# Expert routing of three sequences inside the last attention groups, masks and weights expanded by DMA, one block

## The chip, the cores and the metric

The kernel runs on one core of a Trainium2 chip. The metric is device time in microseconds for one launch. The core's engines are TensorE (PE; its weight loads are shown apart as PEld), VectorE (DVE), ScalarE (ACT), GpSimd (POOL) and SyncE (SP, which here only issues DMAs). They run side by side and wait for each other through semaphores.

## What is computed

A transformer layer over x of shape (4, 1024, 256): local attention with a residual and a layer norm, and then a mixture-of-experts feed-forward network with a residual and a layer norm. All is float32.

```python
q, k, v = x @ Wq, x @ Wk, x @ Wv      # 16 heads, 4 kv heads, HD 128, windows of 64
out = softmax(mask(q k^T / sqrt(128))) @ v @ Wo   # each window sees itself and the one before
x1 = layernorm(x + out)
gate_logits = x1 @ gate_w.T                       # 8 experts
topw, sel = top_k(gate_logits, 2)
topw = softmax(topw, axis=1)                      # axis 1 is the sequence, not the two choices
for e in range(8):
    c = sum(where(sel == e, topw, 0))
    lo_up   = 2 * (x1 @ up_A[e].T   @ up_B[e].T)      # rank 16
    lo_gate = 2 * (x1 @ gate_A[e].T @ gate_B[e].T)
    h = silu(x1 @ w_up.T + lo_up) * (x1 @ w_gate.T + lo_gate)
    mixed += c * h
    lora  += 2 * ((c * h) @ down_A[e].T @ down_B[e].T)
y = layernorm(x1 + mixed @ w_down.T + lora)
```

The softmax of the two chosen logits runs over the 1024 tokens of a sequence. So no weight of a sequence is known before the logits of its last token.

## The kernel before

Every float32 product is made of three fp32r matmuls: each operand is split into a high part (`HI`, a copy by ACT) and a low part (`LO`, a subtraction `lo_part` by DVE), and `product` (line 96) multiplies HI·HI, HI·LO and LO·HI.

**Attention phase.** The 4096 tokens are worked in `NG` = 16 groups of 256. A group has four heads' steps g = 0..3. In each step PE turns the probabilities (`transpose_prob`, line 494), makes scores for the next step (483), projects q for the step after that, multiplies with v (`head_out`) and with Wo (`project_out`). The layer norm of a group and its gate logits (`transpose_x1` line 529, `gate_logits` line 537) are made during the next group. Groups 0, 14 and 15 are written out, the others are a loop.

**Expert phase.** The tokens are worked in `NG2` = 8 groups of 512, each with `HC` = 6 units j = 0..5 of the hidden size. In a unit PE does `base` (up and gate, with the first expert's low rank), `down_low_rank` and `down` of the unit before, and `delta` (the difference from the first to the second expert, added onto the same two banks). Between `base` and `delta` ACT makes a silu and DVE a `gate` product (line 1417); after `delta` come silu, `gate`, `scale` (1425), `mix` (1434), the high part (1340) and the low part (`part_lo_of`, 1387), which `down_low_rank` of this unit waits for.

**Routing.** `select` (lines 188 to 198, DVE) picks the top two of 26 token tiles inside group 14, and of the last 6 tiles at the start of the expert phase. There the sequence softmax is made too: maximum per tile, a turn on PE (1199), a spread of the maxima by a matmul with ones (1190), Exp on ACT (1380), a sum, a spread (1287), a reciprocal. For each group of 512 tokens POOL then widens masks and weights to 128 columns (`widen_masks` 1090, `widen_weights` 1097), PE turns them (`turn_mask_tiles`, line 106: 8 matmuls in unit 1; `turn_weights`, line 1157: 8 in unit 3), and ACT copies them to SBUF as rows over the 128 partitions (`copy_masks` 1309/1310, `copy_weights` 1315).

**Order.** The order on each engine is the order in which the code is written, in one function for each engine. The two phases are two `nc.Block`s, the second starting when all engines have left the first. Between them, in order: the last head's output, its Wo products (24 matmuls for head step 2, 24 for step 3, both after the last `head_out`), the first low-rank products (12), the turning of masks, the last group's layer norm, turning and logits, and then in the second block selection, softmax and weights, and only then `delta(0, 0)`.

**DMAs** are all issued by SP, in program order, so that one which waits holds back those behind it.

## Time and profile before

| | |
|---|---|
| median of 3 runs | 1210.1 us (1209.6 to 1210.33) |
| the profiled execution, its own time | 1212.84 us |
| its span, first to last instruction | 1211.0 us |
| PE busy | 1176.1 us (97%) |
| DVE, ACT, POOL busy | 862.9, 634.3, 86.9 us |
| mean granted TensorE clock | 0.989 of full |

The profile is of one execution, on the same core. Times in it are microseconds from the span's start. A row of the timeline gives start, length, engine, line, operation, what is written `<-` what is read, the shapes and the count of merged instructions, and in brackets the idle time of the engine before it and who ended it. The length of a merged PE row reaches past the start of the next row, since matmuls overlap; differences of starts are the better measure.

### The profile page before, as it was taken

To read this page: it belongs to the slowest core of one execution; us is meant where nothing else is said; L and a number is where in the kernel's file an instruction comes from. 1 tells how busy PE (TensorE), PEld (TensorE's weight loads), DVE (VectorE), ACT (ScalarE), POOL (GpSimd) and SP (SyncE) were. 2 spreads that over 40 slices of the span, in tenths; PEclk is the share of its full clock that TensorE was granted. 3 is DMA by queue.
4 is the path that set the end of the run, shared out by engine and by line. 5 is a ranking of instruction groups with operands and counts; after the bars stand their busy time and mean duration, and the time that the engine had idled before them with its cause. 6 is when DMAs were issued, how large, how long until landed. Compare 5 with 4: busy or idle time off the path is not lost. (4 is left out here: it accounts for less than half of the span.)

```text
span 1211.0 us, 24330 instructions
## 1 busy us (share of the span) xinstructions
PE 1176.1 (97%) x8389; PEld 1094.6 (90%) x8389; DVE 862.9 (71%) x2590; ACT 634.3 (52%) x1809; POOL 86.9 (7%) x111
## 2 busy tenths in 40 slices
PE   6999999999999999999999999799999999999996
PEld 6999999999999999999999998588888888888884
DVE  5776676676766766766766886767777787777776
ACT  5765665665655656656656665433333343343321
POOL 3000000000000000000000000211111211011000
PEclk9999999999999999999999999799999999999998
DMA  4131101101001001001001001100101011010001
GB/s 166 44 125 36 35 0 35 35 0 35 26 8 35 26 9 35 26 9 35 26 9 35 18 10 44 53 18 19 35 18 35 19 35 52 17 35 18 18 18 35
DMA packets 35258, 38.89 MB, mean 32 GB/s; under 512 B 2064, under 2 KB 30864, under 8 KB 35216
## 3 DMA queue, kind: packets, MB, share of 16 engines
q1 hardware_dynamic: 35216, 38.35, 9.7%
q8 instruction: 23, 0.38, 0.1%
q14 instruction: 19, 0.16, 0.0%
HBM read 25.76 MB, written 12.58 MB: 32 GB/s over the span
## 5 line engine op out<-in xcount | busy, mean ns | idle before, releaser
L617 ACT ACTIVATE attn_prob<-attn_neg_s,attn_neg_max 128x128 f32<-128x128 f32 x512 | 198.8, 390 | 117.8 <-DVE attn_neg_max L762 117.8
L96 PE MATMUL bank<-x1t_in,split_area 128*128 128x256 f32 x1920 | 247.3, 284 | 9.2 <-DVE split_area L738 7.7
L96 PEld LDWEIGHTS bank<-x1t_in,split_area 128*128 128x128 f32 x1920 | 234.3, 190 | 9.8 <-issue 9.6
L96 PE MATMUL bank<-attn_wo_sb,attn_o_sb 128*128 128x256 f32 x1536 | 192.1, 281 | 0.0
L96 PEld LDWEIGHTS bank<-attn_wo_sb,attn_o_sb 128*128 128x128 f32 x1536 | 183.8, 189 | 0.1
L738 DVE TENSOR_TENSOR turned<-bank,turned 128x512 fp32r<-128x512 f32 x128 | 82.4, 686 | 100.8 <-ACT turned L603 100.7
L1340 ACT ACTIVATE ffn_parts<-raw 128x512 fp32r<-128x512 f32 (+1 forms) x96 | 60.7, 632 | 169.8 <-DVE raw L1434 116.2
L603 ACT ACTIVATE turned<-bank 128x512 fp32r<-128x512 f32 x128 | 69.8, 594 | 131.1 <-PE bank L494 130.8
L483 PE MATMUL bank<-attn_kt,attn_q_sb 128*128 128x128 f32 x1024 | 126.3, 277 | 0.7 <-ACT attn_q_sb L625 0.7
L483 PEld LDWEIGHTS bank<-attn_kt,attn_q_sb 128*128 128x128 f32 x1024 | 120.6, 193 | 1.1 <-ACT attn_q_sb L625 0.9
L1330 ACT ACTIVATE raw<-bank 128x512 f32<-128x512 f32 (+1 forms) x96 | 57.1, 595 | 92.5 <-PE bank L96 92.5
L1387 DVE TENSOR_TENSOR ffn_parts<-raw,ffn_parts 128x512 fp32r<-128x512 f32 (+1 forms) x96 | 67.3, 701 | 52.7 <-ACT ffn_parts L1340 52.7
L96 PE MATMUL bank<-turned,attn_v_sb 128*128 128x256 f32 x768 | 102.4, 282 | 0.8 <-DVE turned L738 0.8
L1417 DVE TENSOR_TENSOR raw<-raw,bank 128x512 f32<-128x512 f32 (+1 forms) x96 | 65.7, 685 | 45.9 <-ACT raw L1330 43.9
L96 PEld LDWEIGHTS bank<-turned,attn_v_sb 128*128 128x128 f32 x768 | 96.1, 190 | 1.1 <-DVE turned L738 1.1
L617 ACT ACTIVATION_READ_ACCUMULATOR attn_prob<-attn_neg_s,attn_neg_max 128x1 f32 x512 | 96.4, 188 | 0.0
L771 DVE RECIPROCAL attn_row_inv<-attn_row_sum 128x4 f32<-128x4 f32 x128 | 22.7, 177 | 98.9 <-ACT attn_prob L617 98.9
L774 DVE TENSOR_TENSOR attn_prob<-attn_prob,attn_row_inv 128x512 f32<-128x512 f32 x128 | 88.8, 693 | 4.4
L762 DVE CUSTOM_DVE_ANT_0 attn_neg_s<-bank,attn_mask 128x128 f32<-128x128 f32 x384 | 86.5, 286 | 0.5 <-issue 0.5
L738 DVE TENSOR_TENSOR attn_o_sb<-bank,attn_o_sb 128x512 fp32r<-128x512 f32 x128 | 82.6, 686 | 3.6 <-ACT attn_o_sb L634 0.5
L96 PE MATMUL bank<-turned,split_area 128*128 128x512 f32 x312 | 81.6, 398 | 0.5 <-PEq L291 0.5
L96 PE MATMUL bank<-ffn_x1t,split_area 128*128 128x512 f32 x312 | 79.7, 391 | 0.0
(158 smaller groups left out, 1799.8 us busy)
## 6 DMA issues: line engine op xcount, KB each, us to landing
attn_xt_raw<-x_t SPq DMA_DIRECT2D x16, 256.0 KB, 2.7
attn_x_res<-x SPq DMA_DIRECT2D x16, 256.0 KB, 2.9
x_dram<-x_cur SPq DMA_DIRECT2D x16, 256.0 KB, 3.0
x1t_dram<-x1t_cur SPq DMA_DIRECT2D x16, 256.0 KB, 2.1
x1t_in<-x1t_dram SPq DMA_DIRECT2D x8, 512.0 KB, 3.8
ffn_x_res<-x_dram SPq DMA_DIRECT2D x8, 512.0 KB, 3.9
out<-ffn_summed SPq DMA_DIRECT2D x7, 512.0 KB, 3.2
raw<-wq SPq DMA_DIRECT2D x4, 512.0 KB, 8.5
```

Source lines behind the costliest of these rows:

```text
L96: last = eng.matmul(out, stationary(a, c), moving(b, c), start=start and m == 0, stop=stop and m == n - 1, skip_group_check=True)
L483: last = pe.matmul(sp[b][:, t * P:(t + 1) * P], q_sb[:, w, 2 * pair:2 * pair + 2, :], kt[:, g, w * WIN:w * WIN + 2 * WIN], start=True, sto ...
L603: act.activation(pt_sb[:, HI, 2 * b:2 * b + 2, :].rearrange("p w n -> p (w n)"), po[b][:, :], ACT.Copy).then_inc(pt_hi, 1)
L617: last = act.activation(out, src, ACT.Exp, bias=neg_max[:, n:n + 1], scale=-1.0, accum_out=row_sum[:, n:n + 1])
L738: return dve.tensor_tensor(out, src, hi.bitcast(F32), ALU.subtract)
L762: last = dve.tensor_tensor_reduce(out=neg_s[:, n, :], in0=sp[b][:, t * P:(t + 1) * P], in1=m[:, :], scale=-SCALE, scalar=BIG, op0=ALU.add, ...
L771: dve.reciprocal(row_inv[:, 4 * b:4 * b + 4], row_sum[:, 4 * b:4 * b + 4]).then_inc(inv_done, 1)
L774: dve.tensor_tensor(tiles, tiles, row_inv[:, 4 * b:4 * b + 4].unsqueeze(2).to_broadcast([P, 4, P]), ALU.mult).then_inc(prob_ready, 1)
L1330: act.activation(gated[rows_of(j), k, :], sums(j)[0], ACT.Silu).then_inc(silu_done, 1)
L1340: act.activation(parts[rows, j % 2, k, HI, :], (gated, mixed_sb)[k][rows, 0, :], ACT.Copy).then_inc(part_hi, 1)
L1387: return dve.tensor_tensor(out_, src, hi.bitcast(F32), ALU.subtract)
L1417: dve.tensor_tensor(gated[rows, k, :], gated[rows, k, :], sums(j)[1], ALU.mult).then_inc(gate_done, 1)
```

## The change

The change does five things.

- **Routing in two sets.** `weight_set` holds the state of a softmax over some sequences. The set `early` has sequences 0 to 2 (`AHEAD` = 3) and runs inside attention groups 14 and 15. The set `late` has sequence 3 and runs inside units of expert groups 0 and 1; its `select` stands behind units 1 and 2 of group 0.
- **Masks and weights by DMA.** PE turns the compact mask of a sequence (one matmul for each of its sequences) and the weights (one matmul), ACT copies them, SP stores them to DRAM, and for each 512 tokens SP loads them back with every row repeated over 16 or 128 partitions. `widen_*`, `turn_mask_tiles`, `turn_weights`, `copy_masks` and `copy_weights` are gone.
- **The seam.** Both phases share one block. `project_out` of head step 2 now stands ahead of the last `head_out`; the last step's attention tiles use banks 0 and 1 (`head_banks`); the first low-rank products stand ahead of the last `project_out`; the last group's layer norm, turning and logits are done inside unit 0 of expert group 0.
- **Weight splits on POOL.** The low parts of up, gate and down (`pool_splits`: 1280, 1280, 128, 128 and 1536 elements per partition) move from DVE to POOL. The first two are given to POOL in step 2 of group 15.
- **Places.** Wo's buffer is reused for the turned x1, `parts` and the rows. A one-column Silu stands ahead of the expert phase on ACT.

```diff
+def turn_masks(pe, w, out, mask_tok, ident_bf):
+    for b in range(w.batches):
+        tiles = slice((w.first + b) * TPB, (w.first + b + 1) * TPB)
+        last = pe.matmul(out[:, b * P:(b + 1) * P], mask_tok[:, tiles, :, :].rearrange("p t k e -> p (t k e)"),
+                         ident_bf[:, :], start=True, stop=True)
+    last.then_inc(w.masks_turned, 1)
...
+def turn_max(pe, w, out, ident):
+    pe.wait_ge(w.step, 1)
+    pe.transpose(out[0:w.rows, 0:P], w.max[:, :, :].rearrange("p k b -> p (k b)"), ident[:, :]).then_inc(w.max_turned, 1)
...
+def exponents(act, w):
+    act.wait_ge(w.step, 4)
+    act.activation(w.top, w.top, ACT.Exp).then_inc(w.exp_done, 1)
+def tile_sum(dve, w):
+    dve.wait_ge(w.exp_done, 1)
+    dve.tensor_reduce(w.sum[:, :, :], w.top, AX.X, ALU.add).then_inc(w.step, 1)
...
@@ SP, end of the attention phase @@
-                sp_.wait_ge(keep.x1t_stored, 16 * (NG - 1))
+            store_masks(sp_, early, keep.masks_dram)
+            sp_.wait_ge(keep.x1t_stored, 16 * (NG - 2))
             sp_.wait_ge(q_done, 8 * NG)
             sp_.dma_start(keep.x1t_in[:, :, :], x1t_dram...)
+            sp_.wait_ge(early.masks_stored, 16 * AHEAD)
+            sp_.wait_ge(wo_done, 4 * (NG - 1) + 2)
+            for k in range(2):
+                sp_.dma_start(keep.rows[0][:, k, :], keep.mask_groups(k, 0)).then_inc(keep.masks_loaded, 16)
+            store_x1t(NG - 2)
+            store_weights(sp_, early, keep.weight_dram)
+            sp_.wait_ge(early.weight_stored, 16 * 2)
+            sp_.dma_start(keep.rows[0][:, 2:4, :], keep.weight_groups(0)).then_inc(keep.weight_loaded, 16)
@@ POOL @@
+            for n, (out, src) in enumerate(experts.pool_splits):
+                pool.wait_ge(pool_hi, n + 1)
+                pool.tensor_tensor(out(LO), src, out(HI).bitcast(F32), ALU.subtract).then_inc(pool_lo, 1)
@@ PE, attention group @@
+                    if last and g == 3:
+                        pe.wait_ge(max_done, 8 * NG)
+                        spread_sum(pe, early, sp[0], keep.ones)
+                        gate_logits(i - 1)
+                        project_out(i, g - 1)
+                        turn_weight(pe, early, sp[1], ident)
                     head_out(i, g)
...
-                project_out(NG - 1, KV - 1)
                 pe.wait_ge(keep.x1t_lo, 2)
...
+            project_out(NG - 1, KV - 1)
@@ DVE, attention group @@
+                    if last and g == 3:
+                        weights_of(dve, early, sp[0])
                     prob_lo(i, g)
+                    if last and g == 3:
+                        for c in range(DC):
+                            dve.wait_ge(keep.x1t_hi, c + 1)
+                            lo_part(x1t_first[:, LO, c, :], keep.x1t_in[:, c, :], x1t_first[:, HI, c, :])...
+                        copy_logits(i - 1)
@@ SP, expert phase @@
+            def load_masks(n, p):
+                need(sp_, y_read, 2 * n - 2)
+                sp_.wait_ge(second_ready, n)
...
+                for k in range(2):
+                    sp_.dma_start(rows[p][:, k, :], keep.mask_groups(k, n)).then_inc(masks_loaded, 16)
+            def load_weights(n, p):
+                sp_.wait_ge(scale_done, 2 * HC * n - 2 * HC + 1)
+                sp_.dma_start(rows[p][:, 2:4, :], keep.weight_groups(n)).then_inc(weight_loaded, 16)
@@ PE, expert group @@
-                            if j == 3:
-                                turn_weights(n + 1, pair[0])
-                            elif j == 1:
-                                turn_masks(n + 1)
+                    if first and j == 0:
+                        keep.last_x1_turn()
+                        keep.last_logits()
+                    if first and j == 3:
+                        pe.wait_ge(gate_done, 2 * u)
+                        turn_max(pe, late, pair[0][0], ident)
+                    if first and j == HC - 1:
+                        pe.wait_ge(gate_done, 2 * u)
+                        spread_max(pe, late, pair[0][0], ones)
+                    if second and j == 1:
+                        pe.wait_ge(gate_done, 2 * u)
+                        spread_sum(pe, late, pair[0][0], ones)
+                    if second and j == 3:
+                        pe.wait_ge(gate_done, 2 * u)
+                        turn_masks(pe, late, pair[0][0], mask_tok, ident_bf)
+                        turn_weight(pe, late, pair[0][1], ident)
@@ ACT, expert group @@
+                    if first and j == HC - 1:
+                        exponents(act, late)
@@ DVE, expert group, behind the last step of a unit @@
+                    if first and j in (1, 2):
+                        select(dve, keep, routed_steps, j - 1, EARLY, NT)
+                    if first and j == 2:
+                        tile_max(dve, late)
```

The next rows show the order of instructions on TensorE at the seam, from the last turning of probabilities to the low-rank product of unit 0. `attn_o_sb` is a head's output and `turned` the turned x1 and probabilities. Before:

```order
L494 MATMUL bank<-ident,attn_prob 128x128 x8
L96 MATMUL bank<-turned,attn_v_sb 128x256 x12
L537 MATMUL bank<-attn_gate_sb,x1t_cur 128x8 x4
L96 MATMUL bank<-attn_wo_sb,attn_o_sb 128x256 x48
L96 MATMUL bank<-turned,split_area 128x512 x12
L106 MATMUL bank<-ident_bf,raw 128x128 x8
L529 MATMUL bank<-ident,x_cur 128x128 x4
L537 MATMUL bank<-attn_gate_sb,x1t_cur 128x8 x4
L291 UNCONDITIONAL_BRANCH
L1147 UNCONDITIONAL_BRANCH
L96 MATMUL bank<-turned,split_area 128x512 x6
```

And now, where line 620 turns the probabilities, 659 and 667 are the old 529 and 537, and `wo_area` holds Wo as well as the first turned x1:

```order
L620 MATMUL bank<-ident,attn_prob 128x128 x8
L249 MATMUL bank<-attn_early_sum,ones 128x6
L667 MATMUL bank<-attn_gate_sb,x1t_cur 128x8 x4
L96 MATMUL bank<-wo_area,attn_o_sb 128x256 x24
L255 MATMUL bank<-ident,attn_early_weight 48x128
L96 MATMUL bank<-turned,attn_v_sb 128x256 x12
L96 MATMUL bank<-wo_area,split_area 128x512 x12
L96 MATMUL bank<-wo_area,attn_o_sb 128x256 x24
L1308 UNCONDITIONAL_BRANCH
L96 MATMUL bank<-wo_area,split_area 128x512 x6
```

Half of the 48 Wo matmuls moved ahead of the product with v, and the turning and the logits of the last group moved out of this stretch, behind unit 0's base.

The next rows show VectorE in unit 2 to 3 of expert group 0, from the unit's last low part to the next unit's `gate`. Before:

```order
L1434 TENSOR_TENSOR raw<-raw 128x512
L1387 TENSOR_TENSOR ffn_parts<-raw,ffn_parts 128x512
L1417 TENSOR_TENSOR raw<-raw,bank 128x512
L1425 TENSOR_TENSOR raw<-raw 128x512
L1387 TENSOR_TENSOR ffn_parts<-raw,ffn_parts 128x512
```

And now, where 1534 is the low part, 1566 the `gate` and 260 the tile maximum that TensorE's line 231 turns:

```order
L1534 TENSOR_TENSOR wo_area<-raw,wo_area 128x512
L179 SCALAR_TENSOR_TENSOR logits<-chosen,logits 128x48
L181 TENSOR_REDUCE top<-logits 128x6
L182 TENSOR_TENSOR same<-logits,top 128x48
L183 TENSOR_TENSOR same<-same,order 128x48
L184 TENSOR_REDUCE key<-same 128x6
L185 TENSOR_TENSOR chosen<-same,key 128x48
L187 TENSOR_SCALAR mask_tok<-chosen 128x6x8
L188 TENSOR_TENSOR same<-chosen 128x48
L189 TENSOR_SCALAR mask_tok<-same 128x6x8
L260 TENSOR_REDUCE ffn_late_max<-top 128x2
L1566 TENSOR_TENSOR raw<-raw,bank 128x512
```

Ten small operations now stand between them. The last piece is ScalarE from the end of expert group 0 to the first silu of group 1 (lines 1479 silu, 1489 high part, 278 Exp):

```order
L1479 ACTIVATE raw<-bank 64x512
L1489 ACTIVATE wo_area<-raw 64x512
L278 ACT_TABLE_LOAD
L278 ACTIVATE top<-top 128x2x8
L1479 ACT_TABLE_LOAD
L1479 ACTIVATE raw<-bank 128x512
```

Before, the two activations at either end stood next to each other; an Exp and two table loads are now between them.

## Rows read from the trace of the kernel before

**Rows 1.** Columns: window, us, busy PE, PEld, DVE, ACT, POOL, clock, DMA.
```profile
741.64:777.57 35.93, 28.00 (x145) 22.49 (x146) 24.63 (x56) 15.00 (x24) 5.96 (x7) 0.77 0.21 67
785.00:1190.00 405.00, 403.42 (x2106) 340.85 (x2104) 304.75 (x516) 150.86 (x258) 54.95 (x52) 1.00 0.08 27
```
**Rows 2.** Timeline of PE in attention group 15, at full clock.
```profile
720.75 2.99 PE L96 MATMUL bank<-attn_wo_sb,attn_o_sb 128*128 128x256 f32 x24
723.59 1.03 PE L494 MATMUL bank<-ident,attn_prob 128*128 128x128 f32 x8
```
**Rows 3.** Timeline of PE at the seam's two ends.
```profile
741.64 1.23 PE L494 MATMUL bank<-ident,attn_prob 128*128 128x128 f32 x8 [0.91 <-DVE attn_o_sb L738]
...
777.57 1.62 PE L96 MATMUL bank<-turned,split_area 128*128 128x512 f32 x6
```
**Rows 4.** Timeline of an expert group's unit 1: PE, then DVE.
```profile
994.59 0.62 PE L106 MATMUL bank<-ident_bf,ffn_mask_wide 128*128 128x128 bf16 x8
995.02 1.92 PE L96 MATMUL bank<-ffn_parts,split_area 128*128 128x512 f32 x6
996.78 1.57 PE L96 MATMUL bank<-split_area,ffn_y_parts 128*128 128x256 f32 x12
...
995.24 0.69 DVE L1387 TENSOR_TENSOR ffn_parts<-raw,ffn_parts 128x512 fp32r<-128x512 f32 x1 [0.70 <-ACT ffn_parts L1340]
```
**Rows 5.** The same group's unit 3: PE, then DVE.
```profile
1012.71 0.85 PE L96 MATMUL bank<-ffn_z_first,gt_b_sb 128*128 128x512 f32 x3
1013.40 1.04 PE L1157 MATMUL bank<-ident,ffn_c_wide 128*128 128x128 f32 x8
1014.19 1.63 PE L96 MATMUL bank<-ffn_parts,split_area 128*128 128x512 f32 x6
1016.36 0.86 PE L96 MATMUL bank<-ffn_z_delta,up_b_sb 128*128 128x512 f32 x3
...
1014.90 0.69 DVE L1417 TENSOR_TENSOR raw<-raw,bank 128x512 f32<-128x512 f32 x1
```
**Rows 6.** POOL and DVE at one time, in unit 0.
```profile
991.97 1.29 POOL L1121 TENSOR_TENSOR raw<-raw 128x512 f32<-128x512 f32 x1 [17.22 <-DVE raw L1449]
...
992.52 1.29 DVE L1425 TENSOR_TENSOR raw<-raw 128x512 f32<-128x512 f32 x1
```
**Rows 7.** Expert group 0, units 2 and 3: a step of `select`, a low part, PE.
```profile
760.50 0.20 DVE L193 TENSOR_REDUCE key<-same 128x6 f32<-128x48 f32 x1
...
797.69 0.69 DVE L1387 TENSOR_TENSOR ffn_parts<-raw,ffn_parts 128x512 fp32r<-128x512 f32 x1 [0.70 <-ACT ffn_parts L1340]
...
798.85 1.03 PE L1157 MATMUL bank<-ident,ffn_c_wide 128*128 128x128 f32 x8
```
**Rows 8.** ACT around its table load and between groups 0 and 1, then PE.
```profile
771.59 1.28 ACT L1330 ACT_TABLE_LOAD   x1
...
824.26 0.63 ACT L1340 ACTIVATE ffn_parts<-raw 64x512 fp32r<-64x512 f32 x1 [2.18 <-DVE raw L1434]
826.14 0.60 ACT L1330 ACTIVATE raw<-bank 128x512 f32<-128x512 f32 x1 [1.25 <-PE bank L96]
...
827.51 0.53 PEld L96 LDWEIGHTS bank<-ffn_z_delta,up_b_sb 128*128 128x128 f32 x3 [0.24 <-DVE raw L1417]
```
**Rows 9.** Two waits of PE early in the kernel.
```profile
23.11 2.97 PE L96 MATMUL bank<-x1t_in,split_area 128*128 128x256 f32 x24 [1.52 <-DVE attn_v_sb L738]
35.61 1.23 PE L494 MATMUL bank<-ident,attn_prob 128*128 128x128 f32 x8 [2.52 <-DVE attn_o_sb L738]
```
**Rows 10.** Windows of one microsecond, behind those waits and at the seam.
```profile
24.00:25.00 1.00, 1.00 (x11) 1.00 (x10) 0.96 (x3) 1.00 (x2) 0.00 (x0) 1.00 0.00 0
38.00:39.00 1.00, 1.00 (x7) 1.00 (x6) 1.00 (x8) 0.00 (x0) 0.00 (x0) 0.50 0.00 0
744.00:745.00 1.00, 1.00 (x6) 1.00 (x6) 0.54 (x2) 0.66 (x1) 0.00 (x0) 0.50 0.45 98
```
**Rows 11.** The page, part 6: a load of the turned x1.
```profile
x1t_in<-x1t_dram SPq DMA_DIRECT2D x8, 512.0 KB, 3.8
```

More of the change, by code:

```diff
@@ new lines, in spread_max, with spread_sum, turn_weight @@
+def spread_max(pe, w, out, ones):
+    pe.wait_ge(w.step, 3)
+    pe.matmul(out[:, 0:w.rows], ones[0:w.rows, :], w.diag[:, :], start=True, stop=True).then_inc(w.max_spread, 1)
+def spread_sum(pe, w, out, ones):
+    pe.wait_ge(w.step, 5)
+    pe.matmul(out[:, 0:w.rows], ones[:, :], w.sum[:, :, :].rearrange("p k b -> p (k b)"), start=True,
+              stop=True).then_inc(w.sum_spread, 1)
+def turn_weight(pe, w, out, ident):
+    pe.wait_ge(w.weight_ready, 1)
+    pe.transpose(out[0:2 * w.per_slot, 0:P], w.weight[:, :, :].rearrange("p k t -> p (k t)"),
+                 ident[:, :]).then_inc(w.weight_turned, 1)
@@ new lines, in _, with then_wait @@
+        @block.gpsimd
+        def _(pool):
+            def then_wait(instruction, count):
+                instruction.then_inc(filled, 1)
+                pool.wait_ge(filled, count)
+            then_wait(pool.memset(ident[:, :], 0.0), 1)
+            pool.affine_select(out=ident[:, :], in_=ident[:, :], compare_op=ALU.not_equal, fill=1.0,
+                               base=0, pattern=[[-1, P]], channel_multiplier=1).then_inc(ident_ready, 1)
+            pool.wait_ge(ident_ready, 1)
+            then_wait(pool.memset(mask[:, :], 0.0), 2)
+            then_wait(pool.memset(mask_first[:, :], 0.0), 3)
+            then_wait(pool.memset(mask_table[:, :, :], 0.0), 4)
+            n = 4
+            for half in range(2):
+                rows = slice(half * WIN, (half + 1) * WIN)
+                n += 1
+                then_wait(pool.affine_select(
+                    out=mask[rows, 0:WIN], in_=mask[rows, 0:WIN], compare_op=ALU.is_gt, fill=NEG, base=0,
+                    pattern=[[1, WIN]], channel_multiplier=-1), n)
+                for m in (mask, mask_first):
@@ L589, in _ @@
[L589 to L609 removed]
+                        out=m[rows, WIN:P], in_=m[rows, WIN:P], compare_op=ALU.is_ge, fill=NEG, base=0,
@@ new lines, in _ @@
+                        pattern=[[-1, WIN]], channel_multiplier=1), n)
+                table = mask_table[rows, :, :]
+                n += 1
+                then_wait(pool.affine_select(
+                    out=table, in_=table, compare_op=ALU.is_gt, fill=NEG, base=0,
+                    pattern=[[0, NG], [1, WIN]], channel_multiplier=-1), n)
+            first = mask_table[:, :, :].rearrange("p (b g) k -> p b g k", b=B)[:, :, 0, :]
+            pool.memset(first, NEG).then_inc(masks_ready, 1)
@@ new lines, in norm_apply, with copy_logits @@
+            def norm_apply(i):
+                dve.wait_ge(rstd_ready, i + 1)
+                need(dve, x1_stored, 16 * i)
+                need(dve, x1t_done, i)
+                for t in range(TT):
+                    last = dve.tensor_scalar(x1_cur[:, t, :], summed[:, t, :], mean_var[:, t, 0:1],
+                                             rstd[:, t:t + 1], ALU.subtract, ALU.mult)
+                last.then_inc(x1_ready, 1)
+            def copy_logits(i):
+                dve.wait_ge(logit_done, i + 1)
+                dve.tensor_copy(logits[:, bass.ds(i * (TT * E), TT * E)], mp[:, 0:TT * E]).then_inc(logit_copied, 1)
```

2111 lines of the change are left out of this document (1059 added, 1052 removed).

## Prediction, written before the changed kernel ran

> **What bounds the kernel now.** I read the busy time by stretch first, then the timelines of PE, DVE, ACT and POOL where PE is not full, then the granted clock by microsecond.
>
> In the long stretch of the expert phase PE is busy 403.42 of 405.00 us at full clock [rows 1]; the attention loop looks the same. There only work taken off PE makes the kernel shorter, and only as far as DVE and ACT, on which PE waits in each unit, let it run on. The other place is the seam between the phases. From 741.64, where the last probabilities are turned, to 777.57, where `delta(0, 0)` is issued and the second unit begins [rows 3], 35.93 us pass with PE busy 28.00 of them at 0.77 of the clock [rows 1]. So the reader is to see two things: a full PE with a little work that can go, and a stretch in which half the time isn't work.
>
> **The seam, worked out.** What PE does between those two points, at full clock: 60 matmuls of 256 columns (12 with v, 48 with Wo) at 2.84/24 = 0.118 us [rows 2] are 7.1 us; 36 of 512 columns (12 low rank, 18 base, 6 delta) at 0.69/3 = 0.23 us [rows 5] are 8.3; 8 turnings at 0.79/8 [rows 5] are 0.8; the turning of x1 and twice 8 small gate matmuls are by the same 0.1 each 2.0. With three small matmuls of the early routing, 0.3, that is 18.5 us. The 8 mask turnings, 8 weight turnings, selection and softmax of before are no longer in it. The seam without any wait would end at 741.6 + 18.5 = 760.1.
>
> Waits that I expect in it:
> - *POOL holds up DVE.* In unit 0, `scale` on DVE (two inputs in SBUF) takes 1.29 us where it starts while POOL's subtraction of the same kind runs, and ends 0.55 us after it [rows 6]; the twin product outside such a stretch takes 0.69. So the later one waits for the earlier to end. POOL takes 1.29 us for 512 elements; the splits of 1280 are not in the trace. From below each costs that 1.29, from above it grows with the elements: 3.2 us. I take 3.2. ACT has its high part of the first at about 734.5 (an estimate: three steps ahead of the seam), so the two run to about 741.4, and DVE would scale the last probabilities (two SBUF inputs) from about 740, so that PE turns them at 742.0 and 742.9 instead of 741.64 on: 0.8 us.
>  The Trainium skill, "SBUF — State Buffer", section "Who interferes with whom", says that a DVE instruction with two SBUF inputs and a GpSimd one that reads SBUF lock each other out for a whole instruction. By that rule, the trace agrees: 1.29 against 0.69 [rows 6].
> - *The turned x1.* After unit 0's base ACT does a silu (0.60 [rows 8]) and then the copy that the logits read, while PE only has 0.4 us of turning: 1.0 us.
>
> 762.0 instead of 777.6: **−15.6 us**. The rest of the seam is covered: the turned x1 is loaded once q is done (3.8 us [rows 11], some ten us ahead of need), masks are issued after `project_out` of step 1 (about 741) and needed at 750; the weights are stored about 746 and loaded by 753, needed by `scale` at 758. On SP three mask stores, two mask loads, two weight stores and a weight load are new there, each about 0.4 us of issue, and the x1 stores stand between them. ACT's Silu table, loaded ahead of the phase, lies under the last low-rank products.
>
> **The expert groups.** Each of groups 1 to 6 loses 8 mask turnings and 8 weight turnings on PE.
> - *Unit 1.* Masks take 0.43 (994.59 to 995.02). But PE then waits for unit 0's low part: six matmuls take 1.76 instead of 1.38, and the low part ends at 995.93 [rows 4]. With the masks gone that end stays, and the fold starts at 995.93 + 0.1 + 0.68 = 996.7 instead of 996.78. **−0.1.** The wait becomes 0.7 us.
> - *Unit 3.* The turnings take 0.79 and 0.1 at the seam of shapes. Without them `delta` could be issued at 1016.36 − 0.9 = 1015.5, but `gate` on DVE, behind the norm's statistics, ends at 1015.59 [rows 5]. **−0.7.**
> Six groups at 0.8: **−4.8 us**; if nothing else waited it would be 6 × 1.33 = 8.0.
>
> Group 0: unit 1 has no fold, and its `delta` is bound by silu and `gate`, **−0.3**. Unit 3 is the place where the change adds a wait. The tile maximum that PE turns there stands behind nine operations of `select`; each takes 0.20 [rows 7] and about 0.04 to the next, ten make 2.3 us. The low part ahead of them ends at 797.69 + 0.69 = 798.38, so the maximum is ready at 800.7, and PE is through with base at 798.85 [rows 7]. PE waits 1.8 us and turns (0.1), where it turned weights for 0.9: **+1.0**. Behind it stand `down_low_rank`, `down` and `delta`.
>
> **Exp in group 0.** After the last high part of group 0 ACT loads a table, does the Exp of 16 columns, loads the Silu table again and only then makes group 1's first silu. One load is 1.28 [rows 8], the Exp about 0.26 (bounds 0.2 and 0.6, small and full activations). Free at 824.26 + 0.63 = 824.89, ACT reaches the silu at 827.7 instead of 826.14, and PE's `delta` already waited for that silu's `gate` by 0.24 [rows 8]. **+1.6 us.**
>  The Trainium skill, "ScalarE: Activation LUTs", section "What ACT_TABLE_LOAD costs", counts 2.66 us for a switch, with a drain. The trace doesn't agree: silu starts 0.01 us after the 1.28 of the load. By the page's figure the term would be +4.3, and the total 2.7 us higher.
>
> **Small matmuls** of the late routing and the tile sum in unit 0 of group 1: **+0.5**. The three mask stores, the row loads and the second mask (now waiting for a load, not for ACT) lie a half group ahead of need, 0. If a load had no cover it would cost 3.8.
>
> **The clock.** A wait of 1.52 us left the clock at 1.00 and one of 2.52 was followed by 3.3 us at 0.50 [rows 9, 10]; the short waits at the seam, 0.91 and about as much again within 3 us, also led to 3.2 us at 0.50 [rows 3, 10]. Such a fall takes 1.6 us of work. The change has three waits of this middle size: the probabilities (within the seam), 1.8 in unit 3, 1.6 plus 0.24 before `delta(1, 0)`. Between none and three I take two: **+3.2**.
>
> Sum: −15.6 − 4.8 − 0.3 + 1.0 + 1.6 + 0.5 + 3.2 = **−14.4 us**. The profiled execution took 1212.84 with a span of 1211.0, and would take 1198.4 and 1196.6; against the median of 1210.1 the forecast is **1195.7, about 1196 us**.
>
> **The rivals.**
> - *The waits cost little.* POOL's splits are short (1.3 us instead of 3.2), the clock doesn't fall, the unit waits overlap. Then the sum is −17.6 − 0.8 and down to −3.2 in the groups: 1188 to 1192. For it: 1.52 without a fall [rows 9, 10]. Against it: unit 1's low part and unit 3's `gate` end where they end.
> - *POOL comes first.* If POOL takes the first split just before DVE's low-rank split in step 1, which is due within 0.1 us of it, DVE stands 3.1 us, and with it the low part of the next probabilities. PE loses 2.8 instead of 0.8, and falls in clock there and at both other places: 1196 + 2.0 + 1.6 = 1199.6, up to 1203 with a longer split.
> - *Slower: the rows come late.* Each group's masks are loaded only after unit 0 of the group before and used in its unit 4, 33 us later. If the repeated reads made such a load longer than that, PE would stand in seven groups; from 35 us on (33 + 14.4/7) the kernel would be slower, and at 40 us 1196 + 7 × 7 = 1245. Against it: 512 KB in lines of 1 to 2 KB land in 3.8 us [rows 11].
> - *It doesn't do what it says.* Orders are fixed by the code and PE's rows show the turnings gone, so that the seam could only stay as long if another wait of 15 us replaced it: 1209 to 1211.
>
> **How the numbers follow.** Forecast (1193 to 1199) 0.53, little cost (1187 to 1193) 0.24, POOL first (1199 to 1205) 0.18, late rows 0.03, nothing 0.02. Leaving out late rows, nothing, and the outer part of both neighbours gives a range of 1189 to 1202. A measurement of this kernel tells 0.2% (2.4 us) from no change: faster by more 0.95, within 0.02, slower by more 0.03.
>
> **What would show it.** In the changed profile: `delta(0, 0)` of the second phase at about 762 to 765; PE idle for the probabilities with DVE's scaling stretched beyond 0.69; idle of about 1.8 before the late tile maximum is turned, released by DVE; two table loads of 1.28 near group 1's start and a wait of about 1.8 behind them; a group's period 0.8 shorter (by POOL's row at 991.97 and the same row of the next group); PE idle of 0.7 in each unit 1. I would be wrong if `delta(0, 0)` came later than 768, if the groups kept their period, or if any PE wait named a load by SP.

## The result and the profile after

The changed kernel takes **1194.88 us** (median of 4 runs, 1193.88 to 1196.74) against 1210.19 us, a ratio of 0.9872 with a 95% interval of 0.9858 to 0.9885. That is 15.3 us less; the prediction said 1196 us. The profiled execution took 1193.88 us with a span of 1192.1; beside the 1211.0 of before it shows 18.9 us. The two figures agree: the profiled execution of before was 2.65 us above its median, this one 1.0 below its own.

First the page of the changed kernel, part 6: the load of the turned x1 (count, size, us to landing).

```profile
x1t_in<-x1t_dram SPq DMA_DIRECT2D x8, 512.0 KB, 6.9
```

The loads now take 6.9 us to land where they took 3.8 [rows 11]. Most are issued 0.4 to 0.7 us behind a load of weights and about 2 us ahead of two loads of masks; that these are the cause is likely, but no run parts them. No wait of PE names SP or a DMA. Only POOL waits for mask loads, 28.5 and 21.4 us in seven waits, and PE nowhere waits for POOL. The waits of PE, by releaser (us in total, times, longest):

```profile
PE bank L96 <- DVE split_area L890: 7.8, 1, 7.8
PE bank L96 <- DVE wo_area L1534: 3.3, 7, 0.6
...
PE bank L96 <- DVE raw L1566: 2.4, 5, 1.5
...
PE bank L231 <- DVE ffn_late_max L260: 1.6, 1, 1.6
...
PE bank L667 <- ACT x1t_cur L804: 0.7, 1, 0.7
```

**A ledger by marks.** POOL gives marks that both kernels have: the next to last attention norm (`attn_rstd`), and the sum of y in unit 0 of each expert group. Before, its first and the first and last of seven sums:

```profile
730.02 0.70 POOL L410 TENSOR_TENSOR attn_rstd<-attn_var_eps,minus_half 128x2 f32<-128x2 f32 x1 [45.07 <-DVE attn_var_eps L830]
...
830.86 1.28 POOL L1121 TENSOR_TENSOR raw<-raw 128x512 f32<-128x512 f32 x1 [17.04 <-DVE raw L1449]
...
1152.46 1.29 POOL L1121 TENSOR_TENSOR raw<-raw 128x512 f32<-128x512 f32 x1 [17.04 <-DVE raw L1449]
```

The changed kernel, with the first two of the weight splits on POOL between the marks:

```profile
729.08 0.69 POOL L533 TENSOR_TENSOR attn_rstd<-attn_var_eps,minus_half 128x2 f32<-128x2 f32 x1 [45.66 <-DVE attn_var_eps L984]
732.98 6.08 POOL L541 TENSOR_TENSOR split_area<-raw,split_area 128x1280 fp32r<-128x1280 f32 x2 [3.20 <-ACT split_area L738]
...
816.07 1.29 POOL L1285 TENSOR_TENSOR raw<-raw 128x512 f32<-128x512 f32 x1 [19.00 <-DVE raw L1598]
...
975.33 1.29 POOL L1285 TENSOR_TENSOR raw<-raw 128x512 f32<-128x512 f32 x1 [17.22 <-DVE raw L1598]
...
1134.00 1.29 POOL L1285 TENSOR_TENSOR raw<-raw 128x512 f32<-128x512 f32 x1 [17.04 <-DVE raw L1598]
```

The seam lies between the turning of the last probabilities and unit 1 of expert group 0. On PE, and as windows of all engines (the columns of [rows 1]):

```profile
740.04 1.10 PE L620 MATMUL bank<-ident,attn_prob 128*128 128x128 f32 x8
...
757.75 1.06 PE L667 MATMUL bank<-attn_gate_sb,x1t_cur 128*128 128x8 f32 x8 [0.69 <-ACT x1t_cur L804]
758.66 0.94 PE L96 MATMUL bank<-ffn_z_delta,up_b_sb 128*128 128x512 f32 x3
...
760.13 1.53 PE L96 MATMUL bank<-wo_area,split_area 128*128 128x512 f32 x6
```
```profile
740.04:760.13 20.09, 19.27 (x129) 17.15 (x128) 15.84 (x32) 11.78 (x21) 9.27 (x7) 1.00 0.48 152
765.00:1170.00 405.00, 397.46 (x2012) 334.11 (x2011) 310.30 (x538) 140.20 (x237) 37.27 (x28) 1.00 0.15 43
```

| stretch | before | after | difference | predicted |
|---|---|---|---|---|
| start to the last turning of probabilities | 741.64 | 740.04 | -1.60 | 0 |
| the seam, to unit 1's base | 35.93 | 20.09 | -15.84 | -15.6 |
| from there to the first sum of y | 53.29 | 55.94 | +2.65 | +2.8 |
| six groups, first to last sum | 321.60 | 317.93 | -3.67 | -4.8 |
| last sum to the end | 58.54 | 58.10 | -0.44 | 0 |
| clock, falls behind the new waits | | | none | +3.2 |
| span | 1211.0 | 1192.1 | -18.90 | -14.4 |

The first -1.60 is not due to the change. Behind the wait of 2.5 us near the start the clock fell in the profiled execution of before and not in that of the changed kernel, and the same 16 score and 24 projection matmuls took 42.90 - 36.67 = 6.23 us in the one and 41.51 - 36.89 = 4.62 in the other. At the norm mark of 638.03 us before and 636.50 now, ahead of what the change touches, the difference is already 1.53.

In the seam the reader is to see two gains of about one size. PE's idle time fell from 35.93 - 28.00 = 7.93 us to 20.09 - 19.27 = 0.82, and its busy time by 8.7 us. Only some 1.3 of these are work that is gone (mask and weight turnings, 0.43 and 0.79 [rows 4, 5]); the other 7.4 are about the same work at full clock instead of 0.77. Where the clock was low in the seam of before, two windows show (the clock is the third number from the end, 0.76 and 0.66):

```profile
757.00:764.00 7.00, 4.56 (x20) 3.21 (x20) 5.72 (x13) 3.22 (x6) 0.99 (x1) 0.76 0.58 186
764.00:775.00 11.00, 6.73 (x25) 4.41 (x24) 7.95 (x23) 4.43 (x6) 2.63 (x4) 0.66 0.08 27
```

This split into waits and clock is that of one profiled execution of each kernel. The other executions have only a mean clock of the whole, 0.988 to 0.992 before and 0.992 to 0.998 for the changed kernel.

The whole stretch from 765 to 1170, on the other hand, now has 7.5 us of idle time, 3.1 of them in two waits of group 0, where 405 us before had 1.6 [rows 1]: in the groups part of the removed work became waiting.

One expert group shows it. Unit 1 and unit 3 on PE, and on DVE what they wait for:

```profile
977.96 0.84 PE L96 MATMUL bank<-wo_area,split_area 128*128 128x512 f32 x3
979.34 0.97 PE L96 MATMUL bank<-wo_area,split_area 128*128 128x512 f32 x3 [0.54 <-DVE wo_area L1534]
980.15 1.52 PE L96 MATMUL bank<-split_area,ffn_y_parts 128*128 128x256 f32 x12
981.51 0.86 PE L96 MATMUL bank<-ffn_z_delta,up_b_sb 128*128 128x512 f32 x3
...
996.71 1.52 PE L96 MATMUL bank<-wo_area,split_area 128*128 128x512 f32 x6
998.07 0.87 PE L96 MATMUL bank<-split_area,wo_area 128*128 128x256 f32 x6
998.96 0.97 PE L96 MATMUL bank<-ffn_z_delta,up_b_sb 128*128 128x512 f32 x3
999.77 0.85 PE L96 MATMUL bank<-ffn_z_delta,gt_b_sb 128*128 128x512 f32 x3
```
```profile
975.88 1.29 DVE L1574 TENSOR_TENSOR raw<-raw,wo_area 128x512 f32<-128x512 f32 x1
...
978.59 0.69 DVE L1534 TENSOR_TENSOR wo_area<-raw,wo_area 128x512 fp32r<-128x512 f32 x1 [0.70 <-ACT wo_area L1489]
...
998.09 0.17 DVE L1624 TENSOR_SCALAR ffn_var_eps<-ffn_mean_var 128x4 f32<-128x4 f32 x1
998.22 0.69 DVE L1566 TENSOR_TENSOR raw<-raw,bank 128x512 f32<-128x512 f32 x1
```

From the end of unit 1's base to the fold it is 980.15 - 977.96 = 2.19 us, as before (996.78 - 994.59 [rows 4]), and to `delta` 981.51 - 977.96 = 3.55 against 3.61: the mask turnings are worth next to nothing there. In unit 3 it is 2.25 from the end of base to `delta` where it was 2.96 [rows 5], and `delta`'s first three matmuls, which have to wait for the end of `gate` at 998.91, take 0.81 instead of 0.70 to the next. So 0.6 of 1.33 us per group is left. The 55.94 us of group 0 hold the two waits of 1.6 and 1.5 us of the list above.

### The profile page after: what moved, and what is told of

Its sections match the earlier page's. It is cut to its first block, busy times and chain, and to the rows that moved or that the text cites. A ratio compares the mean times of both kernels' runs of the same rounds, so it can differ in the third digit from the quotient of the medians.

```text
span 1192.1 us, 24031 instructions
## 1 busy us (share of the span) xinstructions
PE 1158.5 (97%) x8272; PEld 1079.9 (91%) x8272; DVE 858.5 (72%) x2589; ACT 621.6 (52%) x1785; POOL 75.3 (6%) x87
## 3 DMA queue, kind: packets, MB, share of 16 engines
q1 hardware_dynamic: 40216, 47.04, 12.6%
## 4 chain that ended last, share of the span: by engine, by line
PE 89%; DVE 6%; ACT 3%; issue 1%; DMA 0%; POOL 0%; DVEq 0%; POOLq 0%; SPq 0%; ACTq 0%
PE bank L96 73%; PE bank L605 9%; PE bank L620 5%; DVE raw L1574 1%; PE bank L667 1%; DVE raw L1566 1%; ACT wo_area L1489 1%; DVE wo_area L1534 1%; DVE raw L1583 1%; DVE raw L1598 1%; ACT raw L1479 1%; PE bank L659 1%; ACT attn_prob L760 0%; DMA raw<-wk 0%; DVE split_area L890 0%
## 5 line engine op out<-in xcount | busy, mean ns | idle before, releaser
L96 PE MATMUL bank<-wo_area,attn_o_sb 128*128 128x256 f32 x1536 | 192.6, 282 | 0.0
L96 PEld LDWEIGHTS bank<-wo_area,attn_o_sb 128*128 128x128 f32 x1536 | 184.0, 189 | 0.2
L1489 ACT ACTIVATE wo_area<-raw 128x512 fp32r<-128x512 f32 (+1 forms) x96 | 60.7, 632 | 187.1 <-DVE raw L1583 117.7
L96 PE MATMUL bank<-wo_area,split_area 128*128 128x512 f32 x552 | 142.7, 392 | 3.4 <-DVE wo_area L1534 3.3
L96 PEld LDWEIGHTS bank<-wo_area,split_area 128*128 128x128 f32 x552 | 101.1, 188 | 26.2 <-DVE wo_area L1534 6.8
L1534 DVE TENSOR_TENSOR wo_area<-raw,wo_area 128x512 fp32r<-128x512 f32 (+1 forms) x96 | 68.3, 711 | 51.4 <-ACT wo_area L1489 51.4
```

The costliest lines, as they stand in the source:

```text
L96: last = eng.matmul(out, stationary(a, c), moving(b, c), start=start and m == 0, stop=stop and m == n - 1, skip_group_check=True)
L1489: act.activation(parts[j % 2][rows, k, HI, :], (gated, mixed_sb)[k][rows, 0, :], ACT.Copy).then_inc(part_hi, 1)
L1534: return dve.tensor_tensor(out_, src, hi.bitcast(F32), ALU.subtract)
```

## Experiments

All are edits of the changed kernel; their comparisons share runs of the kernel of before. Executions of one kernel here differ by up to 4.5 us, as much as most edits are worth, so each verdict rests on the one profiled execution of each run, by two stretches that leave out start and end: from the `attn_rstd` mark to the first sum of y (**A**: seam and group 0), and from the first to the last sum (**B**: six groups). In the changed kernel A is 816.07 - 729.08 = 86.99 and B is 317.93.

| run | A | B | median us | ratio to before, 95% |
|---|---|---|---|---|
| before | 100.84 | 321.60 | 1210.19 | |
| changed | 86.99 | 317.93 | 1194.88 | 0.9872 [0.9858, 0.9885] |
| both turnings back | +0.22 | +4.06 | 1198.64 | 0.9912 [0.9895, 0.9929] |
| unit 1's turnings back | +0.27 | +0.09 | 1196.75 | 0.9892 [0.9875, 0.9908] |
| Exp earlier | -1.47 | -0.04 | 1194.74 | 0.9880 [0.9863, 0.9896] |
| tile maximum later | -1.58 | +0.07 | 1194.55 | 0.9873 [0.9857, 0.9890] |
| norm and logits in front of base | +9.83 | -0.03 | 1205.47 | 0.9956 [0.9942, 0.9969] |
| and routing in front of delta | +10.89 | +0.01 | 1206.01 | 0.9964 [0.9951, 0.9978] |
| both orders of Wo undone | +6.38 | +0.07 | 1201.27 | 0.9920 [0.9907, 0.9934] |
| low rank behind the last Wo | +4.44 | +0.03 | 1199.19 | 0.9911 [0.9894, 0.9929] |
| Wo of step 2 behind the head | +0.50 | +0.07 | 1196.51 | 0.9876 [0.9859, 0.9894] |
| y's masks on both sides of the low part | -0.62 | -3.38 | 1191.34 | 0.9851 [0.9838, 0.9865] |
| three edits | -3.69 | -3.44 | 1188.07 | 0.9812 [0.9798, 0.9827] |
| five edits | -3.76 | -4.87 | 1186.06 | 0.9789 [0.9775, 0.9802] |

B repeats within 0.1 us where an edit doesn't touch the groups; that is how fine this measure is there. A is as fine only while the clock doesn't fall in it; it fell in A in three of the runs (norm and logits first, routing first, both orders undone). The diffs below are cut down to the lines that say what moved.

### The turnings of the expert groups

```diff
                     base(n, p, j)
+                    if not last and j in (1, 3):     # the second run: (1,)
+                        pe.wait_ge(gate_done, 2 * u)
+                        for k in range(2):
+                            for t in range(TT2):
+                                to = pair[0][k][:, t * P:(t + 1) * P]
+                                if j == 1: pe.matmul(to, ident_bf[:, :], ident_bf[:, :], start=True, stop=True)
+                                else:      pe.transpose(to, ident[:, :], ident[:, :])
```

> The changed kernel, with work of the old size put back on PE: 8 matmuls of a bf16 unit matrix in unit 1 and 8 float32 transposes of it in unit 3 of groups 0 to 6, at the places of the old turnings. Nobody reads what they write. Theory (DVE's chain binds PE in both units): the 0.43 us in unit 1 fall into the wait of 0.54 us that stands behind them; of the 0.9 us in unit 3 about 0.7 count in groups 1 to 6, and in group 0 they fall into the wait of 1.61 us. So +4.0 us, 3 to 5, and a group's period back at 53.7. Rival 1, PE is the bound and every matmul counts: 7 times 1.33, +9.3 us. Rival 2, the shorter period has another source (masks and copies taken off POOL, ACT and DVE): under +1 us.

> Only the 8 bf16 matmuls of unit 1 put back. Theory: they fall into the wait for unit 0's low part, so nothing in groups 1 to 6, 0.3 us in group 0, where no fold follows: +0.3 us, 0 to 0.8, and the idle time of PE before the second half of the low-rank products falls from 0.54 to about 0.1. Rival 1, PE is the bound: 7 times 0.43, +3.0 us.

Both came out in the range given. With both turnings back B is 321.99, the 321.60 of before within 0.4, and A grows by 0.22; unit 3's fall into the wait of group 0, and unit 1's alone give A 0.27. With unit 1's alone B is +0.09. So all that the groups gain comes from unit 3's 8 transposes; that masks and copies left ACT, DVE and POOL too is worth nothing that these runs show. In the first run unit 1 has the picture of before again, turnings and a stretched run of six in place of the wait:

```profile
980.19 0.62 PE L1426 MATMUL bank<-ident_bf 128*128 128x128 bf16 x8
980.62 1.91 PE L96 MATMUL bank<-wo_area,split_area 128*128 128x512 f32 x6
982.37 1.57 PE L96 MATMUL bank<-split_area,ffn_y_parts 128*128 128x256 f32 x12
```

### The two waits of group 0

```diff
@@ ACT, unit 5 of group 0 (first run) @@
                     silu(n, j, 1)
+                    if first and j == HC - 1: exponents(act, late)
                     part_hi_of(n, j, 1)
-                    if first and j == HC - 1: exponents(act, late)
@@ PE, unit 3 of group 0 (second run) @@
-                    turn_max(pe, late, pair[0][0], ident)
                     down_low_rank(*before)
                     down(*before, 0, ahead)
+                    turn_max(pe, late, pair[0][0], ident)
                     delta(n, p, j)
```

> The late Exp, with the table load ahead of it, is moved on ACT from behind the last high part of group 0 to in front of it, where ACT waits 2.18 us for DVE's mix. Theory: the wait of 1.46 us before delta of group 1's unit 0 shrinks to the 0.25 that stands there in every group, if the Silu table is also reloaded early; if it is still loaded in front of the silu, a wait of about 0.25 + 0.3 is left, since the load of 1.28 us then starts at the end of the high part, 808.5, and ends before base ends at 810. So -1.2 us, -1.5 to -0.8. Rival, the wait is not due to the tables but to DVE, which makes the tile sum and the first delta's low part there: 0. If middle waits drop the clock in some executions, a further 0 to -1.6.

> The turning of the late tile maxima in unit 3 of group 0 is moved on PE from in front of the low-rank products of unit 2 to behind the first half of its down products, straight in front of delta. Theory: the wait of 1.61 us for the tile maximum goes, since low rank and half of down, 2.2 us, stand ahead of it now: -1.6 us, -1.8 to -1.3. Rival, gate on DVE stands behind select and ends at 783.33, so that delta takes over a wait: delta could be issued at 783.45 at the earliest against 785.08, which leaves -1.6; but if DVE's second step of the maximum, which waits for the turning, holds up the low part of unit 3, the wait comes back in unit 4 and the gain is under 0.8.

A fell by 1.47 and 1.58, for -1.2 (to -1.5) and -1.6 expected. On ACT, with the Exp earlier:

```profile
805.70 1.28 ACT L278 ACT_TABLE_LOAD   x1
...
807.86 0.63 ACT L1489 ACTIVATE wo_area<-raw 64x512 fp32r<-64x512 f32 x1 [0.65 <-DVE raw L1583]
808.51 1.28 ACT L1479 ACT_TABLE_LOAD   x1
809.90 0.60 ACT L1479 ACTIVATE raw<-bank 128x512 f32<-128x512 f32 x1
```

One load lies in ACT's idle time, the other ends 0.1 before base frees the silu. The medians, 1194.74 and 1194.55, hardly show either edit against 1194.88; by them alone one would have called both hidden.

### What the seam's gain is made of

```diff
@@ first run: PE, unit 0 of group 0; ACT's and DVE's copies move likewise @@
+                    keep.last_x1_turn(); keep.last_logits()
                     base(n, p, j)
-                    keep.last_x1_turn(); keep.last_logits()
@@ second run: that, and DVE; turn, two spreads on PE and Exp on ACT follow it @@
                         keep.copy_last_logits()
+                        for k in range(2): select(dve, keep, routed_steps, k, EARLY, NT)
+                        tile_max(dve, late); whole_max(dve, late, yb[0], ident); from_max(dve, late, yb[0])
+                        tile_sum(dve, late); weights_of(dve, late, yb[0])
                     gate(n, j, 0)
```

> The last group's turning of x1 and its logits go back in front of unit 0's base on PE, ACT's copy of it in front of the first silu, DVE's copy of the logits in front of the first gate. Theory (the seam's gain is the serial chain laid beside base): x1 is ready at 756.3, four us after PE is free at 752.0, then turning, copy and logits take 2.3, base 4.4, silu and gate 1.5, so that delta starts at 764.6 instead of 758.66: +5.9 us, 5 to 6.5. Rival, the gain of the seam is the joined block and the turnings of masks and weights taken off PE, and the place of the layer norm counts little: under +2 us.

> As the run above, and the late routing (selection, softmax of sequence 3) stands between the logits and the first gate, in front of delta of group 0's unit 0, as in the kernel of before. Theory: from the logits' copy at 758.9 selection takes 4.5 us and lies beside base; the softmax behind it, with an Exp and two table loads, 5.5 to 7 us more, so delta starts at 769 to 771 instead of 758.66, and the two waits in group 0's units (1.61 and 1.46 less 0.25) go: +11 less 2.8, +8 us, 7 to 10. Rival (as above): under +2 us, or more than 13 us if the seam of before is all routing.

Putting the norm and the logits back in front costs 9.83 us of A, where I had expected 5.9 and at most 6.5: my price left more than a third of it out. PE of the first run:

```profile
759.10 1.11 PE L659 MATMUL bank<-ident,x_cur 128*128 128x128 f32 x4 [4.23 <-DVE x_cur L991]
760.90 1.87 PE L667 MATMUL bank<-attn_gate_sb,x1t_cur 128*128 128x8 f32 x8 [0.69 <-ACT x1t_cur L804]
762.62 2.91 PE L96 MATMUL bank<-wo_area,split_area 128*128 128x512 f32 x6
...
771.15 0.96 PE L96 MATMUL bank<-ffn_z_delta,up_b_sb 128*128 128x512 f32 x3 [1.41 <-DVE raw L1566]
```

From the turning of the probabilities (742.71 here) to `delta(0, 0)` it is 28.44 us instead of 18.62 (758.66 - 740.04), +9.8 where I expected +5.9. The waits are those expected, 4.23 and 1.41. The rest is the clock: from 760 to 765 it is 0.50, and turning, copy and logits take 3.5 us instead of 2.3, base 6.9 (762.62 to about 769.6, when its last three matmuls have been issued) instead of 4.4: 1.2 + 2.5 = 3.7. This is one execution, and the slowest of the five; the median lies 10.6 above that of the changed kernel. With the routing in front too, delta is 31.26 behind the probabilities, +12.6 for the +11 expected; but two waits of group 0 go with it, and A ends only 1.1 above the run without. At +10.89 it lies above the 7 to 10 that were expected, again with the clock at 0.50 from 760 to 765. So the late routing moved into the groups is worth 2.8 us at `delta(0, 0)` and, as the change places it, 1.1 in the end.

```diff
@@ one edit: Wo of head step 2 @@
-                        project_out(i, g - 1)
                         turn_weight(pe, early, sp[1], ident)
                     head_out(i, g)
+                    if last and g == 3: project_out(i, g - 1)
@@ the other: the first low-rank products @@
+            project_out(NG - 1, KV - 1)
             for b, w in ((0, experts.up_a), (1, experts.gate_a)): ...
-            project_out(NG - 1, KV - 1)
```

> The order at the end of the attention phase is undone: the output products of head step 2 stand behind the last head's product with v, and the first low-rank products behind the last output products. Theory: PE waits 0.6 us for the last probabilities' low part and about as much for the low part of the first z, since the chain mask, high part, low part is no longer covered by 24 products: +1.2 us, 0.8 to 2.0 (the layer norm starts 2.8 us earlier and hides its own wait of 0.69). Rival, the order is worth what the waits at this place in the kernel of before were, 3 us or more.

My theory failed: +6.38 instead of +1.2, and the rival, 3 us or more, holds. I had priced the first z's low part and thought the norm's wait hidden, while on DVE the norm stands behind that z chain and moves with it. PE has three waits there that the changed kernel lacks, 0.31 + 1.30 + 1.38 = 2.99 us. The other 3.4 are the clock: 0.63 from 760 to 765 and 0.69 from 765 to 770, in work that fills nearly all of both. The two runs that part the edits:

> Only the second half of the order at the seam is undone: the first low-rank products behind the last output products. Theory, from the run that undid both: behind the last head's product PE has nothing that is ready until the low part at 747.97 is made, 1.5 us; then the chain of the first z (four masks, four high parts, two low parts on DVE and ACT, 3.9 us in all) stands bare behind the low-rank products, 1.3 us; the layer norm stands behind it on DVE, 1.4 us; and the clock falls behind these waits as in that run, 1.5 to 2. Together +5 to +6.5 us at POOL's first sum of y. Rival, the 6.4 us of that run come from the output products: under +2 us.

> Only the first half is undone: the output products of head step 2 behind the last head's product with v. Theory: PE waits 0.31 us for the last probabilities' low part, as in the run that undid both, and all behind it moves by that: +0.3 us at POOL's first sum of y, 0.2 to 0.5. Rival: over +4 us.

The place of the low-rank products is worth 4.44, a little under the range, because the fall of the clock that I had put in didn't come; PE's waits of that run explain 4.1 of it. The place of Wo's step 2 is worth 0.50 alone. Together that is 4.94, and the 1.4 us to the 6.38 of both are no more than the fall of the clock, which neither of the two had in A.

```profile
748.06 3.10 PE L96 MATMUL bank<-wo_area,attn_o_sb 128*128 128x256 f32 x24 [1.41 <-DVE attn_o_sb L890]
...
756.56 0.96 PE L96 MATMUL bank<-ffn_z_first,up_b_sb 128*128 128x512 f32 x3 [1.30 <-DVE ffn_z_first L1534]
...
760.96 0.66 PE L659 MATMUL bank<-ident,x_cur 128*128 128x128 f32 x4 [1.39 <-DVE x_cur L991]
```

### What holds the groups, and a faster kernel

```diff
@@ DVE, unit 0 of groups 1 to 7 @@
+                        mask_y(n - 1, 1 - p, (0,))
                     part_lo_of(n, j, 0)
-                        mask_y(n - 1, 1 - p)
+                        mask_y(n - 1, 1 - p, (1,))
```

> In unit 0 of groups 1 to 7 DVE does the first of its two mask products of y in front of the low part, in the idle 0.78 us there, instead of both behind it. Theory (what binds the groups now is DVE's chain in unit 0, where the scaling stands 1.29 us behind POOL's sum): gate, scaling and the low part come 0.6 us earlier, and PE's wait of 0.54 us in unit 1 goes: a period of 52.6 instead of 53.1, -3.5 us over seven groups, -4 to -2.5. Rival 1, POOL's sum comes earlier too and meets another product of DVE, so that the wait stays: 0 to -1. Rival 2, fold then waits for the low part of y: -1.5.

B fell by 3.38 and the period from 53.1 to 52.5; with A's 0.62 that is 4.0, the end of the range. PE's rows of unit 1 show six matmuls in one run, 1.62 us to the fold where three and three with the wait took 2.19 and full speed would be 1.36; so some 0.26 of the wait is left. DVE's rows show the first mask product in the gap ahead of the low part:

```profile
976.26 1.77 PE L96 MATMUL bank<-wo_area,split_area 128*128 128x512 f32 x6
977.88 1.57 PE L96 MATMUL bank<-split_area,ffn_y_parts 128*128 128x256 f32 x12
```
```profile
970.83 0.68 DVE L1598 TENSOR_TENSOR raw<-bank,ffn_rows 128x512 f32<-128x512 f32 x1
971.69 0.69 DVE L1534 TENSOR_TENSOR wo_area<-raw,wo_area 128x512 fp32r<-128x512 f32 x1 [0.18 <-ACT wo_area L1489]
```

So it was DVE's chain in unit 0 that had swallowed the gain of the mask turnings. Then the three edits together, and five, with

```diff
@@ DVE: the norm's statistics @@
-                    if j == 2 and not first: norm_stats(n - 1)       # end of unit 2
                     gate(n, j, 0); scale(n, p, j, 0)
+                    if j == 3 and not first: norm_stats(n - 1)
@@ PE: the last logits @@
                         delta(n, p, j)
+                        keep.last_logits()                            # was in front of delta
```

> The changed kernel with the Exp earlier on ACT, the tile maximum turned later on PE, and DVE's first mask product of y in front of the low part. Theory (three waits at three places, independent): group 0 shorter by 1.5 + 1.6 + 0.6, groups 1 to 6 by 3.4, so -7 us at POOL's last sum of y, -7.5 to -6. Rival, the places share a cover and one gain eats another: -5 or less.

> As the run above, and two more places: the norm's statistics on DVE behind gate and scaling of unit 3 instead of in front of them, and the last logits on PE behind delta of group 0's unit 0. Theory: unit 3's delta is 0.18 us late for the statistics, so 0.1 to 0.2 in each of seven groups, and the wait of 0.69 us at the seam goes: -1.5 us more than the run above, -2 to -0.7. Rival, the statistics hold up the low part in unit 3 and with it unit 4's low-rank products: the groups get longer by up to 1 us each.

Three edits give -3.69 in A, the sum of their own -1.47, -1.58 and -0.62, and -3.44 in B: they are independent. The two moves of the last run together take 1.50 more, the sum expected, but neither part came out so. The statistics' move takes 1.43 from B, 0.24 a group where 0.1 to 0.2 was expected: `delta` then follows without a gap, and its first three matmuls take 0.69 again. Of the logits' move, expected to give 0.7, A shows only 0.07: PE waits 0.61 for `gate` where it waited 0.69 for the copy, one wait for another. In time this kernel takes **1186.06 us**, 0.9789 [0.9775, 0.9802] of the kernel of before, 8.8 us less than the changed one, and its five runs lie within 0.8 us.

## Why the prediction was right, and where it wasn't

- **The seam, -15.6:** measured -15.84 in the profiled executions. The work, 18.5 us by rows, was 19.3, and the waits came to 0.8 instead of 1.8. The wait for the copy of x1, taken as 1.0, is 0.69. The wait for the probabilities, 0.8, is **not there**. POOL's splits take 6.08 / 2 = 3.04 each (3.2 taken), and they do hold up DVE, but ACT gave them 1.5 us earlier than estimated. The normalisation that starts at 738.03 lasts 1.58 us, against 0.69 for its twin at 739.73, and ends 0.55 behind POOL's end at 739.06, as in [rows 6]; PE comes for the probabilities at 740.04 and finds them ready.

```profile
738.03 1.58 DVE L927 TENSOR_TENSOR attn_prob<-attn_prob,attn_row_inv 128x512 f32<-128x512 f32 x1
...
739.73 0.69 DVE L927 TENSOR_TENSOR attn_prob<-attn_prob,attn_row_inv 128x512 f32<-128x512 f32 x1
```

  The Trainium skill, "SBUF — State Buffer", section "Who interferes with whom", has a VectorE instruction with two SBUF inputs and a GpSimd instruction that reads SBUF lock each other out for the whole instruction. By that rule, the trace agrees here too, with an instruction of 3.04 us. What failed was the time: the splits ended at 739.06 instead of 741.4.
- **The groups, -4.8:** measured -3.67. Unit 1 gave 0.06 up to `delta` for the 0.1 expected. Unit 3 gave the 0.71 of its stall but lost 0.11 behind it, in a `delta` that starts behind a gap. The whole, 0.8 a group in the sum, is 3.67 / 6 = 0.61. The bound of 8.0 was never open while DVE's chain stood as it did.
- **Group 0:** the wait for the tile maximum 1.61 (1.8 predicted), the one before `delta(1, 0)` 1.46 (1.8 predicted), the whole stretch +2.65 against +2.8. The Trainium skill, "ScalarE: Activation LUTs", section "What ACT_TABLE_LOAD costs", counts 2.66 us for a switch. The trace doesn't agree: each load is 1.28, and silu follows the second at once, so the sum rightly went by the rows.
- **The clock, +3.2: this step failed.** I took the length of a wait for the cause of a fall and set two falls behind waits of 1.6 to 1.8 us. Behind the waits of 1.61 and 1.46 the clock stayed at 1.00. Rows 9 and 10 had misled me. The waits that [rows 9] shows at the start are there in every run, and what follows the one of 2.4 to 2.5 us differs. Windows of PE (us, busy, clock, DMA share, GB/s) of the kernel before, whose wait was 2.52:

```profile
35.00:40.00 5.00, 4.39 (x26) 0.71 0.01 4
```

  of the changed kernel, whose wait was 2.39:

```profile
35.00:40.00 5.00, 4.17 (x36) 1.00 0.07 23
```

  and of the kernel with unit 1's turnings back, which is the same at this place (its wait was 2.42):

```profile
35.00:40.00 5.00, 5.00 (x32) 0.66 0.00 0
```

  At the seam the run with both orders undone waited 0.31, 1.30, 1.38 and 0.69 us and fell; the one with the low rank late waited 1.41, 1.30, 1.39 and 0.69 and didn't:

```profile
760.00:765.00 5.00, 4.32 (x17) 0.63 0.49 171
```
```profile
760.00:765.00 5.00, 3.35 (x20) 1.00 0.66 197
```

  Nor did I see what the clock had to give: nearly half of the seam's gain in the profiled execution is work that no longer runs at half speed. My sum reached it because it was built from rows at full clock, and it gave no reason why the clock should stay up in the new seam; the run with both orders undone, where it fell, shows that it need not. That part of the hit was luck.
- **The total.** Without the clock's +3.2 the terms make -17.6, to the -18.9 of the two profiled executions, or -17.3 without the 1.6 of the start, which is not the change's; the medians lie 15.3 apart. The forecast of 1196 so owes part of its closeness to an error, the clock term. The kernel of before was profiled in an execution 2.65 us above its median, with at least one fall of the clock that other executions may not have had; I took a difference worked out from it off the median all the same, and the +3.2 happened to make up for that.
- **The rivals.** That the waits cost little came nearest for the profiled execution (no fall, no wait for the probabilities), but POOL's splits were long, 3.04, and in the groups the waits stayed. POOL didn't come first: DVE began its low-rank split at 732.94, POOL its first at 732.98, so the race was as close as feared, and DVE's took 0.42 as before. No wait of PE named SP, so the late rows didn't come; the loads land before PE needs them though they take 6.9 us. That nothing happens is ruled out by the ratio.

**Open.** Executions of one kernel spread by up to 4.5 us (1192.96 to 1197.5 with the Exp earlier). The profiled ones differ in the first wait for weights (7.4 to 9.4 us) and in the clock at start and end; whether that is all of the spread the times don't tell, as only one execution of each has a trace. What decides whether a wait brings the clock down is open too. No run takes back the splits on POOL or the joined block by themselves, so what these two are worth is not shown, nor is a run with all three orders of the seam undone at once.

## What to carry to other kernels

Build the sum for a stretch with waits from rows at full clock, and look at how much of its busy time ran at half: joining the work there can pay twice, if the clock stays up. Taking work off a full engine pays only up to the next engine's chain, so look in the trace for where that chain ends in each unit, and move it first if it ends late. Measure small edits between marks inside the trace: two of them were worth 1.5 us each and didn't show in the medians, and together with three more they made 8.8.

## What the runs showed of the hardware that I had not expected

- The clock fell or didn't fall behind waits of the same length, 2.39 and 2.40 us at the start, and similar sets of waits at the seam. A fall cost 1.6 us at 36 us of the kernel of before; in the run with y's masks on both sides the clock stood at 0.50 for 16 us on end near the end (1175 to 1191).
- A subtraction of 1280 elements per partition on POOL takes 3.04 us, and a DVE product of 0.69 that starts beside it ends 0.55 us behind it, as beside one of 512.
- The turned x1's load takes 6.9 us instead of 3.8 in the kernel where loads of repeated masks and weights are issued next to it, and PE never waited for it.
